# Two loads of 32 blocks in place of four of 16, summed 24 to 8 by two engines

### What does this kernel compute?

```python
def _gn(v, G=16, eps=1e-5):
    g = v.reshape(B_, G, C_ // G, H_, W_)
    m = jnp.mean(g, axis=(2, 3, 4), keepdims=True)
    s = jnp.var(g, axis=(2, 3, 4), keepdims=True)
    return ((g - m) / jnp.sqrt(s + eps)).reshape(v.shape)

xb = ste_sign(_gn(x))
wb = ste_sign(W)
out = x + conv3x3(xb, wb, padding=1)
```

### What was edited?

Blocks 8 to 71 come in two loads of 32 blocks. ScalarE sums at most the last 8 blocks of a load, VectorE the others: 24 of each large load; of the smaller loads each engine sums half, as before. There are ten loads in place of twelve, and the keys of `WARM` move with them: the same bursts stand behind the three loads of four blocks.

```diff
-LOADS = (8,) + (16,) * 4 + (8, 4, 4, 4, 2, 1, 1)
+LOADS = (8, 32, 32, 8, 4, 4, 4, 2, 1, 1)
+
+ACT_MOST = 8
...
-WARM = {6: 5, 7: 4, 8: 4}
+WARM = {4: 5, 5: 4, 6: 4}
...
-        not_kept = psum[:].rearrange("p b c -> p (b c)")[:, 0:max(LOADS) * W // 2]
+        not_kept = psum[:].rearrange("p b c -> p (b c)")[:, 0:ACT_MOST * W]
...
         def dve_part(j):
...
-            return image[:, first:end if j == dve_whole else (first + end) // 2], sums[:, column:column + 1]
+            return image[:, first:end if j == dve_whole else end - min((end - first) // 2, ACT_MOST * W)], sums[:, column:column + 1]
...
         def act_part(j):
...
-            return image[:, first if j == act_whole else (first + end) // 2:end], sums[:, column:column + 1]
+            return image[:, first if j == act_whole else end - min((end - first) // 2, ACT_MOST * W):end], sums[:, column:column + 1]
```

### Where does the old version spend its time?

The page is one execution under the profiler, slowest core; times in us unless marked ns, Lnnn a source line. Parts: engine busy times, 40 slices in busy tenths (PEclk is TensorE's granted clock), DMA queues, the critical chain, the costliest instruction groups (busy, mean ns, idle before and its releaser), DMA issues.

```text
span 129.3 us, 1643 instructions; the slowest of 8 cores (126.9 to 129.3 us)
## 1 busy us (share of the span) xinstructions
PE 60.3 (47%) x618; PEld 37.6 (29%) x618; DVE 71.8 (56%) x92; ACT 61.8 (48%) x67; POOL 21.1 (16%) x53
## 2 busy tenths in 40 slices
PE   0001000100100100139879999999999999980000
PEld 0001000100100100134338555656666666650000
DVE  0005006307207208553849999999999999991000
ACT  3004006207107108353799999999999980000000
POOL 3000000000000000000068676632233130000000
PEclk9999999999999999999999999999999999999555
DMA  3999999999999999999203979999999999999960
GB/s 87 308 256 274 312 335 335 350 342 304 319 357 350 312 331 323 298 317 327 84 3 135 362 282 392 334 343 342 343 331 354 351 330 342 349 327 349 352 221 30
DMA packets 9223, 38.11 MB, mean 295 GB/s; under 512 B 1024, under 2 KB 2048, under 8 KB 8448
## 3 DMA queue, kind: packets, MB, share of 16 engines
q1 hardware_dynamic: 9216, 38.01, 88.8%
HBM read 19.14 MB, written 18.87 MB: 294 GB/s over the span
## 4 chain that ended last, share of the span: by engine, by line
DVE 35%; DMA 32%; SPq 15%; issue 3%; ACT 2%; PE 2%; DVEq 0%; POOL 0%
DMA image<-x_pieces 32%; DVE image L198 30%; SPq L148 15%; DVE win_b L188 5%; ACT win_b L224 2%; PE psum L290 1%; DVE sums L164 0%; DVEq L62 0%; SPq L150 0%; PE psum L264 0%; POOL win_a L241 0%; ACT scaled_totals L214 0%; DVEq L187 0%
## 5 line engine op out<-in xcount | busy, mean ns | idle before, releaser
L290 PE MATMUL psum<-win_a,sign_weights 128*64 128x384 fp8e4 x288 | 48.8, 328 | 1.0 <-DVE win_b L188 0.8
L290 PE MATMUL psum<-win_b,sign_weights 128*64 128x384 fp8e4 x288 | 48.8, 328 | 0.0
L164 DVE TENSOR_REDUCE sums<-image 128x1 f32<-128x3072 f32 (+3 forms) x11 | 20.9, 1898 | 42.8 <-DMA image<-x_pieces 42.8
L198 DVE TENSOR_TENSOR image<-psum,image 128x768 f32<-128x768 f32 (+1 forms) x50 | 43.9, 909 | 0.3 <-PE psum L290 0.2
L209 ACT ACTIVATE psum<-image 128x3072 f32<-128x3072 f32 (+3 forms) x11 | 17.3, 1571 | 42.9 <-DMA image<-x_pieces 42.8
L224 ACT ACTIVATE win_b<-image,minus_mean 128x1536 fp8e4<-128x1536 f32 (+2 forms) x29 | 37.4, 1345 | 0.0
L290 PEld LDWEIGHTS psum<-win_a,sign_weights 128*64 128x64 bf16 x288 | 29.5, 109 | 18.9 <-DVE win_b L188 5.9
L260 PE MATMUL psum<-sums,group_matrix 128*128 128x2 f32 x18 | 4.8, 338 | 54.3 <-DVE sums L164 54.3
L290 PEld LDWEIGHTS psum<-win_b,sign_weights 128*64 128x64 bf16 x288 | 29.5, 109 | 0.0
L242 POOL COPY win_a<-win_b 32x384 int32<-32x384 int32 (+3 forms) x29 | 13.4, 463 | 80.6 <-ACT win_b L224 79.7
L260 PEld LDWEIGHTS psum<-sums,group_matrix 128*128 128x128 f32 x18 | 4.4, 298 | 55.9 <-DVE sums L164 44.2
(11 more groups left out here) (13 smaller groups left out, 2.7 us busy)
## 6 DMA issues: line engine op xcount, KB each, us to landing
out_rows<-image SPq DMA_DIRECT2D x46, 384.0 KB, 6.2
image<-x_pieces SPq DMA_DIRECT2D x4, 3072.0 KB, 32.0
image<-x_pieces SPq DMA_DIRECT2D x2, 1536.0 KB, 29.3
image<-x_pieces SPq DMA_DIRECT2D x3, 768.0 KB, 53.2
out_rows<-image SPq DMA_DIRECT2D x4, 192.0 KB, 5.6
image<-x_pieces SPq DMA_DIRECT2D x1, 384.0 KB, 55.2
image<-x_pieces SPq DMA_DIRECT2D x2, 192.0 KB, 45.4
raw_weights<-weights SPq DMA_DIRECT2D x1, 192.0 KB, 34.0
```

Of the source, the lines that this page charges most:

```text
L164: nc.vector.tensor_reduce(total, part, AX.X, ALU.add).then_inc(dve_summed, 1)
L198: nc.vector.tensor_tensor(in_blocks[:, first:end], psum[:, bank:bank + end - first, 0:W], in_blocks[:, first:end], ALU.add).then_inc(added, 1)
L290: done = nc.tensor.matmul(psum[tile * TILE:(tile + 1) * TILE, k % BANKS, 0:W], sign_weights[:, at:at + TILE], window[:, start:start + W], ...
```

### How long did it take before?

| what | value |
|---|---|
| time, median of 2 runs | 131.78 us (130.94 to 132.63) |
| the profiled execution's own time | 131.37 us |
| its span on the slowest core | 129.3 us (all cores 126.9 to 129.3) |
| VectorE busy | 71.8 us, 56% |
| ScalarE busy | 61.8 us, 48% |
| TensorE busy | 60.3 us, 47% |
| DMA queue of loads and stores | 88.8% of 16 engines' span |
| HBM read, written | 19.14 MB, 18.87 MB |

### Faster or slower?

Run time went up by 1.6%.

The changed kernel took 133.49 us (median of 11 runs, 132.66 to 135.61) against 131.60 us of the kernel before (median of 10, 130.44 to 132.87). The ratio is 1.0162, with a 95% interval of 1.0115 to 1.0209: slower by 2.1 us (1.5 to 2.75), and whether by more than 2% is at the edge of the interval.

The account below looks back on a forecast made before the run. Loads were taken to bound the kernel until 63 us and stores behind that. Late bursts of zeros delay the matmul of the last sums by 3.3 us: 131.8 plus 3.3 gives 135.1, predicted as 135.0 us, range 133.3 to 136.6.

Parts of the forecast that it names:

- The loads bound the first half and the stores the second, so a later mean moves the end.: Whole kernel: loads bound it until 63 us, stores behind that to 125 us; a later mean moves the whole store stream.
- A sum of 24 blocks takes 9.75 us.: VectorE's sum of the second large load: at 1.04 ns an element about 9.75 us, from 49.12 to 58.87 us.
- VectorE ends 0.9 us late.: VectorE's last reductions: the queue behind the second large load ends near 64.6 us in place of 63.7, 0.9 us later.
- TensorE multiplies it: the matmul of the last sums stands behind three late bursts.: TensorE's queue: bursts behind the three four-block sums start late; the last sums' matmul behind them ends 3.3 us later.
- The bursts start at 62.1 us and that matmul ends near 67.4.: TensorE: bursts run 62.1 to 64.4, 64.5 to 66.2, 66.3 to 67.3 us; matmul ends near 67.4 instead of 64.14.
- Nothing behind it shrinks.: Behind the matmul of the last sums: no later work gets shorter, so its whole 3.3 us delay reaches the end.
- That costs 3.3 us, 135.0 us in all.: Whole kernel: 131.8 plus 3.3 gives 135.1 us, predicted as 135.0; chance 0.62 for slower by over 2%.
- The other side, 133.7 us: the bursts run faster, or the large loads land sooner.: Counter-case: bursts at 0.255 us a matmul against 0.458, or loads about 1 us sooner; delay some 2 us, 133.7 us.

### Why was the prediction right in its cause and too high in its size?

The main cause of the outcome is that bursts of zeros on TensorE, which stand behind the sums of three small loads, began too late and held up the matmul of the last sums. In the changed kernel the mean starts 3.58 us behind VectorE's end on the mean of the cores, 0.71 us before. Three runs show it from three sides. With the changed loads and sums kept and only the bursts moved between the sums, the time was 1.0048 of that of the kernel before (1.0002 to 1.0093). With all thirteen zeros put behind the last load of four blocks in the kernel before, and nothing else changed, it was 1.0281 (1.0202 to 1.0360). With both large loads kept but summed half and half, so that VectorE is not late, it was 0.9990 (0.9947 to 1.0034).

*The loads bound the first half and the stores the second, so a later mean moves the end.* This held. The stores run on for some 8 us after the engines are done in both profiles, and from the first store to the end a core takes 60.2 us before and 60.3 us after on the mean of the eight. The prediction's premise that VectorE is idle before every reduction holds for ten of its eleven.

*A sum of 24 blocks takes 9.75 us.* The trace has 9.75.

*VectorE ends 0.9 us late.* This term was mis-sized. In relation to ScalarE's last reduction VectorE ends 0.4 us later than before (1.20 against 0.81 us). The prediction added the durations of single reductions, 15.45 us for the seven; in a chain without waits they took 14.91, about 0.09 us less for each that follows another. The Trainium skill, page "VectorE: DVE Perf Modes", section "The DRAIN you can't avoid", says that the next operation starts when the pipeline of the one ahead is empty, and earlier if it is not held; the 14.91 us in place of 15.45 are in line with the earlier start.

*TensorE multiplies it: the matmul of the last sums stands behind three late bursts.* This was the mechanism. The last sums were there at 63.61 on core 0 and their matmul began at 67.17. The Trainium skill, page "TensorE: Matmul & The Clock Gate", section "The mechanism" of Part 3, calls matmuls "strict FIFO, no reordering"; the trace agrees, with TensorE busy for all 3.87 us between VectorE's end and the mean.

*The bursts start at 62.1 us and that matmul ends near 67.4.* The end was met, at 67.45 us on core 0, but by luck: two errors cancelled. The second large load was summed from 48.70 us, not from 49.12, and the chain of reductions was shorter, so the first burst began at 61.48. The second and third burst were put at 1.68 and 1.02 us, as in the kernel before, and they took 1.87 and 1.53, so the third ended at 67.33, where 67.3 was forecast.

*Nothing behind it shrinks.* On core 0 this held, where the nine zeros behind the last sums took 2.10 us before and after. On the mean of the cores they took 2.48 us before and 2.10 after, so of the 2.9 us by which the mean fell back behind VectorE's end (3.58 against 0.71) the first convolution kept 2.5.

*That costs 3.3 us, 135.0 us in all.* This step failed by size: measured were 2.1 us (1.5 to 2.75), 133.49 us, inside the range of 133.3 to 136.6 but near its lower end. The larger chance, 0.62, was given to slower by over 2%, and the 1.6% measured lies below that, though the interval reaches to 2.09%. The delay of the mean was 3.31 us on core 0, the one core whose rows the prediction had read, and there the kernel before is at its best: the mean follows VectorE's end by 0.47 us and the first convolution by 2.33. On cores 2, 3, 6 and 7 of that same execution the kernel before already lost time at this place: the third burst took 1.87 us, not 1.02, the mean came 0.69 to 1.11 us behind VectorE's end, and the first convolution 3.0 to 3.9. Core 7 of the kernel before, in the timeline:

```profile
63.23 1.87 PE L252 MATMUL psum<-zeros 128*128 128x512 bf16 x4
64.89 0.43 PE L264 MATMUL psum<-sums,group_matrix 128*128 128x4 f32 x2
```

Taken over the eight cores the first convolution fell back by 5.44 - 2.94 = 2.5 us behind VectorE's end. The expected term was thus the loss of a core on which the kernel before loses least; the mean of the cores is nearer to the 2.1 us, though the time is that of the slowest core. With VectorE's own 0.4 us the mean makes 2.9 us, and ScalarE's last reduction started 0.7 us sooner in the changed kernel's profile, which leaves 2.2. Whether that 0.7 us belongs to the change or to the one execution stays open.

*The other side, 133.7 us: the bursts run faster, or the large loads land sooner.* The time came near that. The first reason is not it: the first burst still took 2.29 us on every core, and the three bursts together took 5.2 to 5.7 us on seven of the eight cores (4.6 on the eighth), where 2.29, 1.68 and 1.02 us, 4.99 in all, were forecast. The second is neither shown nor excluded: in the changed kernel's profile ScalarE's last reduction started 0.7 us sooner, but with both large loads kept and VectorE not late the time was 0.9990 of that of the kernel before (0.9947 to 1.0034), so a gain of 0.7 us is at the edge of what that interval allows.

The first attempt to undo the loss shows a limit of the theory. With the bursts moved far ahead, on ScalarE's sums alone, the mean was on time (0.80 us) but the kernel stayed at 1.0148 (1.0078 to 1.0218): on six of eight cores the nine zeros behind the last sums took 3.5 to 4.0 us in place of 2.1, and the convolutions started behind them. So moving the bursts out of the way was not enough: what TensorE does behind the last sums also depends on the pace it has then. With the bursts between the sums, the last three zeros just ahead of the matmul for the last load of four blocks, the nine kept the fast pace on four cores, and on four they took 3.6 to 3.8 us.

### What carries over to other kernels?

When work is moved between engines, look at what is queued behind its results on a third engine: filler work that was free while it ran in a wait stands on the critical path once its trigger comes late, and an engine that was slowed by 0.4 us can cost 2 us. Such filler has two ends to place: early enough that the queue is empty when the result arrives, and, as the runs with the bursts moved ahead suggest, late enough that the engine is still at its fast pace. Here an even split of the large loads did it best (0.9990); tied to ScalarE's sums instead, the bursts cost 0.5% between the sums and 1.5% far ahead of them. And read the cost of such a step from all cores, since the core on the page can be the one on which the kernel before loses least there.

### What did the runs show of the hardware?

The same matmul of zeros, 512 columns, ran at two paces. In the first burst the weight loads follow one another by 0.43 us (61.86, 62.29, 62.72 us in the changed kernel), the pace of 1.2 GHz; the nine behind the last sums take 2.10 us, 0.23 each, near that of 2.4 GHz. The granted clock of the windows reads 1.00 in both stretches, so there only the durations tell the pace. It did show the slow pace where TensorE had been fast before: 0.55 over nine zeros of 3.78 us, in the next paragraph.

Short waits came before a loss of the fast pace on some cores. In the run with the changed loads and the bursts moved between the sums, core 6 ran three zeros in 0.81 us at a granted clock of 1.00, waited 1.02 us for the last sums, and then took 3.78 us for nine at 0.55. Cores 1, 3 and 5 did the same after waits of 0.54 us (3.57 to 3.79 us at 0.55 to 0.57); cores 0, 4 and 7 waited 0.75, 0.54 and 0.54 us there and took 2.10 us at 1.00. So the length of that wait does not tell the cores apart. What does, in this one execution, is an earlier wait: on the four slow cores TensorE's matmuls also waited 0.23 to 0.39 us for VectorE just ahead of the three zeros, on the others at most 0.07 us. Whether that is the cause stays open: in the run with the bursts far ahead, core 4 lost the pace too (0.59 over nine zeros of 3.54 us) and shows no such second wait for VectorE. The Trainium skill, page "TensorE: Matmul & The Clock Gate", section "Loop structure matters more than you think", warns of long waits between matmuls, after which they run cold. Here the four cores ran cold after waits of about 1 us and less.

A load of 49152 bytes a partition was neither faster nor slower than two of 24576, as far as the time can tell: 0.9990 (0.9947 to 1.0034) with both in place.
